# Four graph layers on eight cores: two attention-term rows by DRAM transfers in place of TensorE transposes, with new orders and PSUM banks

**Profile.** How to read it: one execution, slowest core, us unless ns; L and a number is a source line. 1 busy time by engine, 2 the same in 40 slices (tenths; PEclk the granted TensorE clock), 3 DMA queues, 4 the chain that set the end, 5 groups by cost and what they waited for, 6 DMA issues and landing times.

```text
span 91.6 us, 1809 instructions; the slowest of 8 cores (89.7 to 91.6 us)
## 1 busy us (share of the span) xinstructions
PE 85.4 (93%) x586; PEld 79.6 (87%) x586; DVE 64.7 (71%) x247; ACT 60.7 (66%) x191; POOL 54.8 (60%) x100
## 2 busy tenths in 40 slices
PE   5999949999999998999999999999999999899950
PEld 4778949999999996899999988998999989799840
DVE  0411998498997964999968856638569478676790
ACT  5003404789877948239579599669999998989300
POOL 4070698377988999664976370594764764379300
PEclk9999985899999999999999999999999999999999
DMA  2988999971000000000000000000000000000353
GB/s 44 228 186 265 361 326 307 244 237 56 0 0 0 0 4 11 0 0 0 0 0 0 7 0 0 0 0 0 0 4 7 0 0 0 4 0 0 124 200 135
DMA packets 4293, 6.29 MB, mean 69 GB/s; under 512 B 438, under 2 KB 2748, under 8 KB 4284
## 3 DMA queue, kind: packets, MB, share of 16 engines
q1 hardware_dynamic: 4284, 6.19, 23.3%
HBM read 5.14 MB, written 1.05 MB: 68 GB/s over the span
## 4 chain that ended last, share of the span: by engine, by line
PE 63%; POOL 11%; DVE 9%; DMA 7%; ACT 2%; issue 2%; SPq 1%; ACTq 0%
PE psum L66 40%; DMA x<-x_in 7%; PE psum L1131 6%; POOL x L446 3%; PE psum L1246 3%; POOL att_rest L453 2%; DVE y L1850 2%; PE psum L1231 2%; PE psum L1185 2%; DVE w_lo L1702 2%; POOL att L449 2%; POOL rstd L465 1%; PE psum L1196 1%; PE psum L1164 1%; POOL normed L469 1%
## 5 line engine op out<-in xcount | busy, mean ns | idle before, releaser
L66 PE MATMUL psum<-w_hi,h_hi 128*128 128x258 f32 (+4 forms) x84 | 27.2, 340 | 1.5 <-DVE w_lo L1702 1.2
L66 PE MATMUL psum<-w_lo,h_hi 128*128 128x258 f32 (+4 forms) x84 | 25.4, 317 | 0.0
L66 PE MATMUL psum<-w_hi,h_lo 128*128 128x258 f32 (+4 forms) x84 | 19.0, 330 | 0.0
L66 PEld LDWEIGHTS psum<-w_hi,h_hi 128*128 128x128 f32 x84 | 16.2, 193 | 2.2 <-DVE w_lo L1702 1.3
L66 PEld LDWEIGHTS psum<-w_lo,h_hi 128*128 128x128 f32 x84 | 16.4, 195 | 0.4
L66 PEld LDWEIGHTS psum<-w_hi,h_lo 128*128 128x128 f32 x84 | 12.6, 194 | 0.2
L1137 PE MATMUL psum<-ones_r 128*128 128x512 f32 x16 | 6.7, 596 | 1.0 <-DVE ones_r L1686 1.0
L486 POOL TENSOR_SCALAR normed<-x,negtotal 128x256 f32<-128x256 f32 x8 | 3.8, 483 | 4.9 <-ACT negtotal L744 4.9
L1729 DVE BATCH_NORM_STATS2 stats<-x 128x6 f32<-128x256 f32 x8 | 3.0, 410 | 5.1 <-DMA x<-x_in 5.1
L1137 PEld LDWEIGHTS psum<-ones_r 128*128 128x128 f32 x16 | 4.8, 305 | 2.1 <-DVE ones_r L1686 1.0
L679 ACT ACTIVATE h_hi<-psum 128x512 fp32r<-128x512 f32 x4 | 2.4, 598 | 6.2 <-PE psum L1164 6.1
(11 more groups left out here) (185 smaller groups left out, 274.8 us busy)
## 6 DMA issues: line engine op xcount, KB each, us to landing
x<-x_in SPq DMA_DIRECT2D x4, 256.0 KB, 6.7
y_out<-y SPq DMA_DIRECT2D x8, 128.0 KB, 1.8
w_all<-weights_in SPq DMA_DIRECT2D x1, 770.0 KB, 9.2
w_all<-weights_in SPq DMA_DIRECT2D x1, 642.0 KB, 10.8
w_setup<-setup_in SPq DMA_DIRECT2D x2, 262.5 KB, 4.4
adjT<-adjT_in SPq DMA_DIRECT2D x4, 128.0 KB, 8.1
attention_rows<-attention_in SPq DMA_DIRECT2D x1, 512.0 KB, 7.4
adj<-adj_in SPq DMA_DIRECT2D x4, 128.0 KB, 9.9
```

The costliest lines, as they stand in the source:

```text
L66: last = pe.matmul(out, a, b, start=(start and n == 0), stop=(stop and n == len(steps) - 1), skip_group_check=seeded)
```

**Timings so far.**

| what | value |
|---|---|
| time, median of 3 runs | 93.28 us (93.27 to 93.31) |
| profiled execution, its own time | 93.39 us |
| its span, slowest core (6) | 91.6 us |
| spans of the eight cores | 89.7 to 91.6 us |
| granted TensorE clock, cores 3 and 6 | 0.980 and 0.981 of full |
| granted TensorE clock, the other six | 0.993 to 1.000 |
| TensorE busy, core 6 | 85.4 us, 93% |
| VectorE, ScalarE, GpSimd busy | 64.7, 60.7, 54.8 us |
| chain that ended last, by engine | TensorE 63%, GpSimd 11%, VectorE 9%, DMA 7% |

**Task.**

```python
h = jnp.maximum(_layernorm(x), 0.0)          # before every layer
# layer one (not shown): softmax-like attention by queries and keys, adj * exp(q k)
# layer two
Xw = h @ Wv + bv
sj, si = Xw @ aw[:d, 0], Xw @ aw[d:, 0]
e = leaky_relu(sj[:, None, :] + si[:, :, None] + ab[0], 0.2)
alpha = A * jnp.exp(e)
transition = alpha / (alpha.sum(-1, keepdims=True) + 1e-12)
H, Xk = 0, h
for k in range(3):
    H = H + Xk @ Wk[k] + bk[k]
    Xk = transition @ Xk
x = x + relu(H)
# layer three, h computed again
Wh = h @ W
e = leaky_relu(Wh @ a[:256] + swapaxes(Wh @ a[256:], 1, 2), 0.2)
attention = softmax(where(adjacent > 0.5, e, -9e15), axis=1)
x = x + elu(attention @ Wh)
# layer four (not shown): x + softmax(sum(scores * adj)) * v
```

**Change tried.** The two transposes are gone. The column is written to a DRAM scratch of 2 by 128 numbers and read back, repeated to all 128 partitions, into the tile that the activation then works on in place. Both transfers are issued by the sync engine, each waiting for the one before. The key-query weights are multiplied, split and consumed by halves, and their products stand ahead of the first transposes of the data. Nearly all orders of calls and all PSUM banks are new; the functions are otherwise the same. The core of it:

```diff
+sj_passed, wh1_passed = (... dram_tensor(f"{n}_{p}", [G, N], F32) for p in range(PAIRS) ...)
 # sync engine
+def do_put_sj(p):
+    sync.dma_start(sj_passed[p].rearrange("j n -> n j"), hop2_cols[:, p, 1], ...).then_inc(s_rows[p], 16)
+def do_get_sj(p):
+    sync.dma_start(leaky1[:, p], sj_passed[p].partition_broadcast(P)).then_inc(s_rows[p], 16)
+def do_put_wh1(p):   # the same from cols2[:, p, 0] to wh1_passed[p]
+def do_get_wh1(p):   # the same into att2[:, p]
+wait hop2_cols 1; do_put_sj(0); wait rows[0] 16; do_get_sj(0)
+wait hop2_cols 2; do_put_sj(1); wait rows[1] 16; do_get_sj(1)
+wait hop2_cols 3; do_put_sj(2); wait rows[2] 16; do_get_sj(2)
+wait hop2_cols 4; do_put_sj(3); wait wh_cols 2; do_put_wh1(0); wait rows[3] 16; do_get_sj(3)
+wait rows[0] 48; do_get_wh1(0)
+wait wh_cols 4; do_put_wh1(1); wait rows[1] 48; do_get_wh1(1)   # and so for pairs 2 and 3
 # TensorE
-def do_sjrow(p, j): pe.transpose(sjrow(p)[:, j], hop2_cols[:, p, 1, j:j+1].broadcast_to([N, P]), ident)
-def do_wh1row(p, j): pe.transpose(wh1row(p)[:, j], cols2[:, p, 0, j:j+1].broadcast_to([N, P]), ident)
-def do_key_query_weights(c): for m in range(C): ...
+def do_key_query_weights(c, m): ...          # one half
-def do_keyq_hi(p): for m: all of c
+def do_keyq_hi(p, c): for m: one c
 # TensorE, the start of the order
-turn0(0,0); turn0(0,1); key_query_weights(0); key_query_weights(1); warm_up(1) x3
-value_rows; key_query_biases; keyq_hi(0); bias_sums; val0_hi(0,1); turn0(1,0); keyq_lo(0); val0_hi(0,0); turn0(1,1)
+warm_up(1); key_query_weights(0,1); key_query_weights(0,0); turn0(0,1); key_query_weights(1,0); key_query_weights(1,1)
+value_rows; turn0(0,0); bias_sums; warm_up(1); key_query_biases; keyq_hi(0,0); keyq_hi(0,1); warm_up(1)
+turn0(1,1); turn0(1,0); val0_hi(0,0); val0_hi(0,1); keyq_lo(0)
 # ScalarE
-leaky1[:, p, j] <- Prelu(sjrow(p)[:, j] + bias)
+leaky1[:, p, j] <- Prelu(leaky1[:, p, j] + bias)
-att2[:, p, j] <- Prelu(wh1row(p)[:, j] + bias)
+att2[:, p, j] <- Prelu(att2[:, p, j] + bias)
-do_upper_kq()
+do_upper_kq(m)                               # one half; the same for VectorE's do_lower_kq
 # GpSimd, the start of the order
-rstd0(1); negmean0(1); xb(0); norm0_1(1); xb(1)
+negmean0(1); rstd0(1); norm0_1(1); xb(1); xb(0)
 # TensorE, from the cols of pair 0 to its transT
-hop2_lo(0); mix0(3); sjrow(0); hop10_hi(0,1); mix0(2); hop10_hi(0,0); turn1(1); hop10_lo(0); transT(0)
+hop2_lo(0); score0(2,0); turn1(1); hop10_hi(0,1); hop2_hi(1); hop2_lo(1); mix0(2); hop10_hi(0,0); mix0(3,0)
+hop10_lo(0,1); mix0(3,1); hop10_hi(1,1); hop10_lo(0,0); transT(0)
 # TensorE, from wh(3) to mix2(3)
-turn2(3); vqk_lo(0,1); vqk_hi(0,0); vqk_lo(0,0); wh_hi(3); turn3(1); wh_lo(3); mix2(2,1); adjk(0); wh1row(3)
-mix2(2,0); vqk_hi(1); w3row(0); vqk_lo(1); mix2(3,0)
+turn2(3); vqk_hi(0,0); wh_hi(3); wh_lo(3); vqk_hi(0,1); vqk_lo(0,0); turn3(1); vqk_lo(0,1); mix2(2); adjk(0)
+vqk_hi(1,0); w3row(0); vqk_lo(1,0); vqk_hi(1,1); vqk_lo(1,1); adjk(1,0); sum3(0); mix2(3,0)
```

More of the change, by code:

```diff
@@ L32 @@
 WARM_BANK = 3
[L33 to L53, removed]
-QK_BANK = (None, None, None, 6)
[L55 to L59, removed]
+KQW_BANK = 6
+SMALL0_BANK = 2
+VBIAS_BANK = 1
+TURN0_BANK = (0, 1, 1, 6)
+TURN1_BANK = (5, 6, 5, 6)
+TURN2_BANK = (4, 6, 3, 3)
+TURN3_BANK = (0, 1, 4, None)
+KEYQ_BANK = (6, 0, 3, 0)
+SCORE0_BANK = (6, 1, 3, 2)
+TRANST_BANK = (4, 4, 2, 4)
+W3ROW_BANK = (0, 1, 3, None)
+ADJK_BANK = (5, 5, 4, None)
+MIX2_BANK = (1, 3, 3, 0)
+VAL0_BANK = (3, 2, 0, 6)
+MIX0_BANK = (4, 4, 0, 4)
+HOP2_BANK = (4, 2, 2, 6)
+HOP10_BANK = (6, 0, 0, 5)
+WH_BANK = (4, 3, 1, 1)
+VQK_BANK = (6, 2, 0, 6)
+QK_BANK = (None, None, None, 6)
+TURN3F_BANK = (None, None, None, 5)
+ADJKF_BANK = (None, None, None, 4)
+W3ROWF_BANK = (None, None, None, 4)
+SUM3_BANK = (4, 7, 3, None)
+SUM3F_BANK = (None, None, None, 3)
 def accumulate(pe, out, terms, start=False, stop=False, seeded=False):
@@ L134, in graph_layers_kernel @@
         leaky1, alpha = (sb(n, PAIRS, G, N) for n in ("leaky1", "alpha"))
+        sj_passed, wh1_passed = ([nc.dram_tensor(f"{n}_{p}", [G, N], F32).ap() for p in range(PAIRS)] for n in ("sj_passed", "wh1_passed"))
         rowsum1, rowinv1 = (sb(n, PAIRS, G) for n in ("rowsum1", "rowinv1"))
@@ L201, in graph_layers_kernel @@
         s_store = sem("store")
+        s_rows = [sem(f"rows_{i}") for i in range(PAIRS)]
+        s_xb = sem("xb")
+        s_penalty = sem("penalty")
+        s_bias_terms = sem("bias_terms")
+        s_colrstd3 = sem("colrstd3")
         s_pool_constants = sem("pool_constants")
@@ L364, in do_load_adj @@
                 last.then_inc(s_load_adj[p], 16)
+            def do_put_sj(p):
+                last = sync.dma_start(sj_passed[p].rearrange("j n -> n j"), hop2_cols[:, p, 1], allow_slow_non_contiguous=True)
+                last.then_inc(s_rows[p], 16)
+            def do_get_sj(p):
+                last = sync.dma_start(leaky1[:, p], sj_passed[p].partition_broadcast(P))
+                last.then_inc(s_rows[p], 16)
+            def do_put_wh1(p):
+                last = sync.dma_start(wh1_passed[p].rearrange("j n -> n j"), cols2[:, p, 0], allow_slow_non_contiguous=True)
+                last.then_inc(s_rows[p], 16)
+            def do_get_wh1(p):
+                last = sync.dma_start(att2[:, p], wh1_passed[p].partition_broadcast(P))
+                last.then_inc(s_rows[p], 16)
             def do_store(p, j):
@@ L391, in _ @@
             do_load_adj(3)
+            sync.wait_ge(s_hop2_cols, 1)
+            do_put_sj(0)
+            sync.wait_ge(s_rows[0], 16)
+            do_get_sj(0)
+            sync.wait_ge(s_hop2_cols, 2)
+            do_put_sj(1)
+            sync.wait_ge(s_rows[1], 16)
+            do_get_sj(1)
+            sync.wait_ge(s_hop2_cols, 3)
+            do_put_sj(2)
+            sync.wait_ge(s_rows[2], 16)
+            do_get_sj(2)
+            sync.wait_ge(s_hop2_cols, 4)
+            do_put_sj(3)
+            sync.wait_ge(s_wh_cols, 2)
+            do_put_wh1(0)
+            sync.wait_ge(s_rows[3], 16)
+            do_get_sj(3)
+            sync.wait_ge(s_rows[0], 48)
+            do_get_wh1(0)
+            sync.wait_ge(s_wh_cols, 4)
+            do_put_wh1(1)
+            sync.wait_ge(s_rows[1], 48)
+            do_get_wh1(1)
+            sync.wait_ge(s_wh_cols, 6)
+            do_put_wh1(2)
+            sync.wait_ge(s_rows[2], 48)
+            do_get_wh1(2)
+            sync.wait_ge(s_wh_cols, 8)
+            do_put_wh1(3)
+            sync.wait_ge(s_rows[3], 48)
+            do_get_wh1(3)
             sync.wait_ge(s_out, 1)
@@ L446, in do_xb @@
                 last = pool.tensor_tensor(x[:, p], x[:, p], value_bias[:, 0:1, :].broadcast_to([P, G, D]), ALU.add)
+                last.then_inc(s_xb, 1)
             def do_att0(p):
@@ L544, in _ @@
             do_att0(0)
+            pool.wait_ge(s_aggr0, 8)
+            do_mom0(2)
+            do_negmean0(2)
             pool.wait_ge(s_mom0, 4)
@@ L566, in _ @@
             do_norm1(0, 1)
[L567 to L572, removed]
             pool.wait_ge(s_aggr1, 4)
+            do_negmean1(1)
             do_mom1(1)
+            pool.wait_ge(s_mom1, 2)
+            do_rstd1(1)
+            pool.wait_ge(s_rstd1, 2)
+            do_norm1(1, 0)
+            do_norm1(1, 1)
             pool.wait_ge(s_load_adjT[2], 16)
@@ L660, in _ @@
             do_norm3p(3, 0)
+            pool.wait_ge(s_square3, 6)
             do_rstd3(2)
@@ L669, in _, with do_upper_kq @@
         def _(act):
-            def do_upper_kq():
-                last = act.activation(w_hi[:, :, KQ:KB + 1], kqw, ACT.Copy)
+            def do_upper_kq(m):
+                last = act.activation(w_hi[:, m, KQ:KB + 1], kqw[:, m], ACT.Copy)
                 last.then_inc(s_weights_upper, 1)
@@ L719, in do_leaky1 @@
             def do_leaky1(p, j):
-                last = act.activation(leaky1[:, p, j], sjrow(p)[:, j], ACT.Prelu, bias=hop2_cols[:, p, 0, j:j + 1], alpha=SLOPE)
+                last = act.activation(leaky1[:, p, j], leaky1[:, p, j], ACT.Prelu, bias=hop2_cols[:, p, 0, j:j + 1], alpha=SLOPE)
                 last.then_inc(s_leaky1, 1)
@@ L763, in do_leaky2 @@
             def do_leaky2(p, j):
-                last = act.activation(att2[:, p, j], wh1row(p)[:, j], ACT.Prelu, bias=cols2[:, p, 1, j:j + 1], alpha=SLOPE)
+                last = act.activation(att2[:, p, j], att2[:, p, j], ACT.Prelu, bias=cols2[:, p, 1, j:j + 1], alpha=SLOPE)
                 last.then_inc(s_leaky2, 1)
@@ L894, in _ @@
             do_val0_out(2)
+            do_exp0(3, 1)
             act.wait_ge(s_kbias, 4)
-            act.wait_ge(s_score0, 8)
+            act.wait_ge(s_score0, 7)
             do_exp0(2, 1)
-            do_exp0(2, 0)
             act.wait_ge(s_hop2_lo, 2)
             do_hop2_cols(0)
-            act.wait_ge(s_att0, 4)
+            act.wait_ge(s_score0, 8)
+            do_exp0(2, 0)
+            act.wait_ge(s_turn1, 4)
+            do_hi1(1)
+            act.wait_ge(s_att0, 3)
             do_att0_up(2)
             do_hop2_up(0)
```

(203 more changed lines are left out.)

915 lines of the change are left out of this document (411 added, 504 removed).

**Effect.** The changed kernel takes 215.1 us (median of 10 runs, 213.2 to 217.7) against 93.3 us before: 2.31 times as long, with a 95% interval of 2.296 to 2.327. It is 121.8 us slower.

What follows compares the result with a forecast made beforehand. It took TensorE, busy for all 20.0 us from 50 to 70 us, to bound the middle. Its sum: 93.3 - 2.0 (transposes) + 1.3 (stalls) - 0.4 (start) - 0.7 (clock) = 91.9 us as stated, range 90.1 to 94.4 us.

Steps and rivals of the forecast that it cites:

- four terms: Whole kernel: 2.0 us off for transposes, 1.3 us added by stalls, 0.4 us off at the start, 0.7 us off for clock.
- the latency of the transfers: Row round trip through DRAM: 1.8 us per transfer, two in a row 4 to 5 us, against some 0.3 us before.
- 1.3 us of stalls: TensorE waiting for rows, near 1 us at layer two's pair 0; stalls together give back 1 to 1.5 us.
- Its way to slower: Column transfer of 4-byte pieces takes 3 us or more, round trips pass 5.5 us, stalls pile up: 94.5 us; slower 0.28.
- The 2.0 us for sixteen transposes less: TensorE's packed stretch, 50 to 70 us: eight transpose pairs of about 0.25 us removed, 1.8 to 2.2 us off.
- the 0.4 us for the start: Start: pair 1's transposes fill the wait for value weights, its normalisation no longer stands behind the value bias; 0.4 us off.
- The 0.7 us for the clock of the slow cores: After the value-weights wait, clock averaged 0.66 over 5 us on slow cores, costing about 1.5 us; half counted as gain.
- The overlap: Layer two, pair 0: some 9 us needed, about 7.5 us of TensorE work placed there; later pairs about 10 us filler.

**Why the prediction was wrong.**

It forecast 91.9 us, faster, from four terms. The measured time is 215.1 us, and the main cause lies in one of them, the latency of the transfers: **the write of the column to DRAM lands after 17.4 us, not after about 2.** It is 256 pieces of 4 bytes that fall side by side in 1 KB. Seven such writes in the chain that ended last make 58% of the span, 124 us. With all sixteen transfers left out the kernel took 92.65 us. With them in place but the write made one contiguous row of 1 KB from one partition (of other values), it took 94.4 us; with the same 256 pieces set 512 bytes apart (and a weight row read back), 102.0 us.

- **The step that failed: "a transfer issued on an idle queue lands 1.8 us after its issue; two in a row make 4 to 5 us", and from it 1.3 us of stalls.** The 1.8 us came from stores of 128 KB with rows of 1 KB from each partition, and was taken over without a reason to a transfer of another form. From the issue of the write to the landing of the read it was about 22 us (17.4 + 5.0), and the transfers cost 122.4 us where 1.3 us had been forecast. With pieces 512 bytes apart the first row's write was issued at 31.6 us, and ScalarE could go on at 38.9 us. That is 7.3 us, and the kernel lost 9.3 us against the one with no transfers at all (102.0 against 92.65). With the contiguous row the trip was 5.8 us and the loss 1.8 us (one execution of each of these two kernels). So the stall term would have been nearly right for a trip of 5.8 us, and a trip 1.5 us longer already costs several times as much.
- **The warning was in the prediction and was priced far too low.** Its way to slower had the column "take 3 us or more" because of its 4-byte pieces, with 94.5 us as the outcome. The cause was named, but the size was a guess with no row behind it, and the range ends at 94.4 us, just short of that guess. No row of the trace before shows a scattered write of this kind, so the range should have been far wider upwards.
- **How the time is spent.** The packets of the second write are over by 52.3 us, 4.9 us after its issue; those of the first by 34.7 us, 3.3 us after its issue. Then the core's DMA engines stand still for 12.6 us, with 0 packets in that stretch, while the semaphore's increments come in one by one until 65.3 us (until 47.0 us for the first write). The Trainium skill, page "DMA: Bandwidth & Descriptors", section "Anatomy of one DMA — SWDGE (gpsimd) path", states for transfers issued from GpSimd that the semaphore can't fire before the last byte is confirmed in the target memory, and that this receipt is most of a transfer's fixed time, which can be surprisingly long when the target is HBM. The trace of these transfers, issued from the sync engine, fits that: packets over by 52.3 us, landing at 65.3 us. The same page's "Rules for kernel authors" says that a non-contiguous last dimension becomes one descriptor per element. The trace has 256 pieces for a write, and the kernels with them 64 and 512 bytes apart show that this count alone is cheap (1.6 to 2.5 us). What is dear is that the pieces are neighbours in a small area.
- **The 2.0 us for sixteen transposes less and the 0.4 us for the start are not there.** The prediction read the transposes' price from a TensorE that was busy for 20.0 of 20 us, and placed all sixteen in that stretch (50 to 70 us); eight of them are there, the others start between 34.1 and 49 us and at 74 us. With the transposes gone, all new orders in place and no transfers, the kernel took 92.65 us, 0.6% less than before (0.1 to 1.1%). TensorE has 16 instructions fewer, but on core 0, at full clock, it was busy for 83.9 us against 83.3 us before, and the span was 90.0 us against 89.7 us. Between 50 and 85 us it waited 1.2 us more. So 100% busy was no sign that each removed instruction shortens the kernel. Whether the new late orders cost what the transposes had cost wasn't separated.
- **The 0.7 us for the clock of the slow cores is there.** Before, ten of 13 executions had one to three cores with a mean clock of 0.98, and took 93.2 us (median); the three without took 92.2 us. With the new start and no transfers, none of nine executions had such a core; they took 92.5 us. From 12 to 17 us the clock was 1.00 on all cores, with and without transfers, where cores 3 and 6 had 0.66 before. This is the whole gain of 0.5 us, and the transfers buried it.
- **The sum itself.** 93.3 - 2.0 + 1.3 - 0.4 - 0.7 is 91.5 us, not 91.9. It changes nothing in the outcome.
- **The overlap.** The prediction let the stalls of pairs overlap with other pairs' work, and counted 7.5 us of TensorE work for pair 0's wait. That was right: TensorE had 7.6 us of work. But the row came 21 us after the write's issue. One sync engine issues all sixteen transfers in one order and waits between write and read, so pair 1's write, ready at 35 us, was issued only at 47.4 us. In the hole TensorE's clock fell to half (0.50 from 47.4 to 52.6 us); its mean over the span was 0.74, where all cores had 0.98 or more before.

**What to carry to other kernels.**

A transfer's latency may be taken from the trace only for a transfer of the same form: not its kilobytes but its pieces, their size and how close they lie decide. To turn a column into a row, a TensorE transpose of a quarter of a microsecond a pair is hard to beat. If it has to go through DRAM, the side that is written should be contiguous or its pieces 64 bytes or more apart, and the round trip needs 6 to 7 us of slack (5.8 and 7.3 us measured). Before paying latency to relieve the busiest engine, run the kernel with that work simply left out: here the kernel with neither transposes nor transfers showed a prize of 0.5 us, and that came from the clock.

**What the runs showed of the hardware.**

- A write of 256 pieces of 4 bytes to DRAM lands after 17.4 us when they are neighbours, 6.9 us at 8 bytes apart, 2.0 to 2.5 us at 32, and 1.6 to 2.5 us at 64 and 512 (medians of a core's four, all with eight cores writing at once). A contiguous 1 KB row from one partition let the next transfer be issued 1.1 us after its own issue.
- While such a write completes, no DMA packet of the core is seen (0 packets in 12.6 us): a DMA share near zero does not mean that no transfer is pending. The semaphore's sixteen increments are spread over that time, from 52.8 to 65.3 us.
- Reading one 1 KB row to all 128 partitions took 5.0 to 5.5 us in the changed kernel and 3.6 us when it read a weight row in the kernels with pieces 64 and 512 bytes apart, against 1.8 us for a store of as many bytes. That the row was just written is not enough to make it slow: behind a contiguous write such a read took at most 3.4 us. With scattered writes 8 and 32 bytes apart the reads of a weight row took 5.2 and 4.5 us.
- The granted clock of the early stretch (12 to 17 us) was 0.66 on two of eight cores before and 1.00 on all eight with the new start. Over all, a core with such a start had a mean clock of 0.98 and a span about 1 us longer (91.3 and 91.6 us against 89.7 to 90.4 us).
